# A graph layer gathers each edge row once, copies query columns three groups ahead, and packs its tile numbers

**Profiler page.** How to read it: one execution, slowest core, us unless ns; L and a number is a source line. 1 busy time by engine, 2 the same in 40 slices (tenths; PEclk the granted TensorE clock), 3 DMA queues, 4 the chain that set the end, 5 groups by cost and what they waited for, 6 DMA issues and landing times. The chain is left out here.

```text
span 6888.2 us, 133399 instructions
## 1 busy us (share of the span) xinstructions
PE 5169.2 (75%) x25665; PEld 4137.9 (60%) x25667; DVE 4929.0 (72%) x16285; ACT 3631.2 (53%) x10138; POOL 4063.4 (59%) x4853
## 2 busy tenths in 40 slices
PE   7566666666666665999989777878787777776499
PEld 5355555555555550899955666666666666654398
DVE  5677777777777776333356888988898888878622
ACT  4344444444444444433311788888888888854133
POOL 4677777777777774000011777777777777754122
PEclk9677777777777775999999899999999999987699
DMA  5444444444444447111145888888888888865211
GB/s 146 114 132 132 132 132 132 132 132 132 133 132 131 132 122 231 59 54 55 55 138 182 293 290 287 287 288 286 288 287 289 286 288 287 288 207 188 70 55 46
DMA packets 628917, 1214.11 MB, mean 176 GB/s; under 512 B 107668, under 2 KB 334856, under 8 KB 628582
## 3 DMA queue, kind: packets, MB, share of 16 engines
q0 software_dynamic: 244608, 752.35, 35.6%
q1 hardware_dynamic: 313460, 368.96, 17.8%
q10 hardware_dynamic: 70514, 89.90, 3.8%
HBM read 1074.36 MB, written 136.43 MB: 176 GB/s over the span
## 5 line engine op out<-in xcount | busy, mean ns | idle before, releaser
L655 POOL DMA_INDIRECT e_R<-hq_d,e_idx x1856 | 1767.7, 952 | 557.8 <-issue 544.5
L1683 POOL DMA_INDIRECT h_R<-qv_d,h_idx x1856 | 1756.9, 947 | 555.1 <-issue 519.2
L1734 PE MATMUL h_pA<-h_R,h_OH 128*128 128x256 f32 x3712 | 1024.8, 438 | 493.3 <-ACT h_OH L1783 399.7
L722 PE MATMUL e_pA<-e_R,e_W 128*128 128x256 f32 x3712 | 1275.0, 518 | 0.0
L1734 PEld LDWEIGHTS h_pA<-h_R,h_OH 128*128 128x128 f32 x3712 | 799.4, 221 | 718.3 <-ACT h_OH L1783 388.6
L722 PEld LDWEIGHTS e_pA<-e_R,e_W 128*128 128x128 f32 x3712 | 977.5, 270 | 214.1
L1719 PE MATMUL h_pK<-h_kt,h_OHT 128*128 128x256 f32 x3712 | 846.2, 380 | 23.1 <-DMA h_kt<-k_d 15.2
L1719 PEld LDWEIGHTS h_pK<-h_kt,h_OHT 128*128 128x128 f32 x3712 | 703.6, 190 | 128.1 <-DVE h_prod L1811 17.2
L760 ACT ACTIVATE e_ab<-e_dab 128x8 f32<-128x8 f32 x232 | 48.4, 208 | 1339.2 <-DVE e_dab L871 1339.2
L1783 ACT ACTIVATE h_OH<-h_OH,h_ssum,h_minus 128x128 f32<-128x128 f32 x1856 | 739.3, 480 | 7.8
L1811 DVE TENSOR_TENSOR h_prod<-h_pK,h_R 128x1024 f32<-128x1024 f32 x464 | 560.9, 1221 | 241.3 <-DMA h_R<-qv_d,h_idx 224.2
(11 more groups left out here) (321 smaller groups left out, 8603.9 us busy)
## 6 DMA issues: line engine op xcount, KB each, us to landing
h_kt<-k_d SPq DMA_DIRECT2D x928, 128.0 KB
e_drow<-drow_d SPq DMA_DIRECT2D x232, 256.0 KB
h_drow<-drow_d SPq DMA_DIRECT2D x232, 256.0 KB, 5.7
e_R<-hq_d,e_idx POOLq DMA_INDIRECT x1856
h_R<-qv_d,h_idx POOLq DMA_INDIRECT x1856
x_d<-f_x SPq DMA_DIRECT2D x98, 256.0 KB, 3.0
gxrow<-x_d SPq DMA_DIRECT2D x98, 256.0 KB, 2.6
qv_d<-p_qvk ACTq DMA_DIRECT2D x98, 256.0 KB, 2.1
```

What stands on the lines that cost most here:

```text
L655: g.indirect_dma_start(R[:, r, n // CH, n % CH, :], None, s.hq_d[:, :], bass.IndirectOffsetOnAxis(ap=idx[:, h, u % IRUN, n:n + 1], axis=0) ...
L722: last = pe.matmul(pA[:, u % 2, half, n % 2, :], W[:, u % 2, n * CH + j, :], R[:, u, n, j, 0:D], start=j == 0, stop=j == CH - 1)
L1683: g.indirect_dma_start(R[:, r, n // CH, n % CH, :], None, s.qv_d[:, :], bass.IndirectOffsetOnAxis(ap=idx[:, k, r, n:n + 1], axis=0)).then_ ...
L1734: last = pe.matmul(pA[:, n // 2, n % 2, :], OH[:, u % 2, n * CH + j, :], R[:, u % DEEP, n, j, D:], start=j == 0, stop=j == CH - 1)
```

**Timings so far.**

| what | value |
|---|---|
| median of three runs | 6889.43 us |
| the profiled execution, its own time | 6890.13 us |
| its span in the profile | 6888.2 us |
| TensorE busy | 5169.2 us (75%) |
| VectorE busy | 4929.0 us (72%) |
| ScalarE busy | 3631.2 us (53%) |
| GpSimd busy | 4063.4 us (59%) |
| all gathers of the first edge stage | 1767.7 us busy, 952 ns each, 557.8 us idle before them |
| all gathers of the second edge stage | 1756.9 us busy, 947 ns each, 555.1 us idle before them |

**Computes.**

```python
h = x @ Wv + bv                      # x is layer-normed
q = h @ wq + bq
k = h @ wk + bk
e = q[src] + k[dst]
c = where(e > 0, e, 0.2 * e)
m = segment_max(c, dst)
ex = exp(c - m[dst])
attn = ex / segment_sum(ex, dst)[dst]
out = segment_sum(h[src] * attn[:, None], dst)
```

**Change tried.** Each of the 831 rows is gathered once, into a ring of 24 row slots that is refilled in blocks of four; items find their row by a slot number. SyncE loads the source indices straight from a new input, watches the landings, and frees blocks. ScalarE issues the loads of destinations and segment marks in SyncE's place, and copies each group's query values from the slots into `qcol`, three groups ahead of their use. Two tile numbers and two slot numbers stand in one packed word, four slot numbers in another; VectorE and TensorE unpack them. The table of source indices is stored to DRAM by `item_tables` and loaded again at layer 1, whose code is otherwise the same.

```diff
+RELAY = 4
+TBITS, SBITS = 7, 5
+RBLOCKS = -(-EROWS // RELAY)
+RING0 = 6
+SLOTS0 = RING0 * RELAY
...
+def unpack_tiles(eng, s, b):
+    tiles = []
+    for k in range(GROUP // 2):
+        pair = eng.value_load(s.pair_i[0:1, ds(b * (GROUP // 2) + k, 1)], min_val=0, max_val=2 ** 24 - 1)
+        tiles += [(pair & (2 ** TBITS - 1)).with_bounds(min_val=0, max_val=TILES - 1),
+                  ((pair >> TBITS) & (2 ** TBITS - 1)).with_bounds(min_val=0, max_val=TILES - 1)]
+    return tiles
+
+def unpack_slots(eng, s, b):
+    four = eng.value_load(s.four_i[0:1, ds(b, 1)], min_val=0, max_val=2 ** 20 - 1)
+    return [((four >> (SBITS * n)) & (2 ** SBITS - 1)).with_bounds(min_val=0, max_val=SLOTS0 - 1) for n in range(GROUP)]
...
 item_tables, sync:
+                sp.wait_ge(m_done, IBLOCKS)
+                sp.dma_start(s.src_td[:, :], src_t[:, :, :].rearrange("p i c -> p (i c)")).then_inc(m_keep, 16)
+                sp.wait_ge(m_keep, 16)
 item_tables, vector (cut):
+                link(v.tensor_tensor(row_f[:, :], item_no[:, :], trep[:, :], ALU.subtract))
+                v.tensor_scalar(turn[:, :], row_f[:, :], turn_at[:, 0:1], None, ALU.is_ge).then_inc(m_turn, 1)
...
+                v.scalar_tensor_tensor(s.pair_i, two_s[:, :], float(2 ** (2 * TBITS)), two_t[:, :], ALU.mult, ALU.add)
+                v.scalar_tensor_tensor(s.four_i, two_s[:, 1::2], float(2 ** (2 * SBITS)), two_s[:, 0::2], ALU.mult, ALU.add)
 edges0, buffers:
-        R = sb("e_R", [P, RING, GROUP, CH, D + 1])
-        idx = sb("e_idx", [P, 2, IRUN, COLS], I32)
+        R = sb("e_R", [P, SLOTS0, CH, D + 1])
+        idx = sb("e_idx", [P, 2, SLOTS0, CH], I32)
+        qcol = sb("e_qcol", [P, 2, GROUP, CH])
 edges0, gpsimd:
-                    for n in range(COLS):
-                        g.indirect_dma_start(R[:, r, n // CH, n % CH, :], None, s.hq_d[:, :],
-                                             bass.IndirectOffsetOnAxis(ap=idx[:, h, u % IRUN, n:n + 1], axis=0)
-                                             ).then_inc(m_g[r], 16)
-                turns(g, GROUPS, 2 * IRUN, gather)
+                        g.wait_ge(m_free, 2 * RING0 * i + u - RING0 + 1)
...
+                    for r in range(k * RELAY, (k + 1) * RELAY):
+                        for j in range(CH):
+                            g.indirect_dma_start(R[:, r, j, :], None, s.hq_d[:, :],
+                                                 bass.IndirectOffsetOnAxis(ap=idx[:, cycle, r, j:j + 1], axis=0)
+                                                 ).then_inc(m_g[k], 16)
+                turns(g, RBLOCKS, 2 * RING0, gather)
 edges0, sync:
+                def landed(i, u):
+                    sp.wait_ge(m_g[u % RING0], 16 * CH * RELAY * (2 * i + u // RING0 + 1))
+                    sp.sem_inc(m_ready, RELAY)
...
+                        done = sp.value_load(s.done_i[0:1, ds(freed, 1)], min_val=1, max_val=ITEMS)
+                        sp.wait_ge(m_sum, done)
+                        sp.sem_inc(m_free, 1)
 edges0, tensor:
-                    tiles = load_tiles(nc, s, ENGINE.PE, b)
+                    tiles = unpack_tiles(pe, s, b)
...
-                                             R[:, u, n, j, 0:D], start=j == 0, stop=j == CH - 1)
+                                             R[:, ds(slots[n], 1), j, 0:D], start=j == 0, stop=j == CH - 1)
 edges0, scalar:
+                def copy_queries(i, u):
+                    b = RING * i + u
+                    rows = act.value_load(s.ready_i[0:1, ds(b, 1)], min_val=1, max_val=EROWS)
+                    slots = unpack_slots(act, s, b)
+                    act.wait_ge(m_ready, rows)
+                    for n in range(GROUP):
+                        last = act.copy(qcol[:, u % 2, n:n + 1, :], R[:, ds(slots[n], 1), :, QCOL])
+                    last.then_inc(m_qcol, 1)
                 def step(i, u, left=None):
                     factors(i, u)
                     if left != 0:
                         weights(*after(i, u, RING))
                     rescale(i, u)
+                    if left is None or left > 2:
+                        load(*after(i, u, RING, 3))
+                        copy_queries(*after(i, u, RING, 3))
 edges0, vector:
-                    v.tensor_tensor(z[:, 0, :, :], R[:, u, :, :, QCOL], kS[:, :, :], ALU.add).then_inc(m_v, 1)
+                    v.tensor_tensor(z[:, 0, :, :], qcol[:, u % 2, :, :], kS[:, :, :], ALU.add).then_inc(m_v, 1)
...
-                            tiles.extend(load_tiles(nc, s, ENGINE.DVE, b - 1))
+                            tiles.extend(unpack_tiles(v, s, b - 1))
```

More of the change, by code:

```diff
@@ L46 @@
 PAIRS = GROUP // 2
-IRUN = 4
+RELAY = 4
[3 more added lines that the diff above has]
+SLOTS0 = RING0 * RELAY
+RPAD = -(-EROWS // SLOTS0) * SLOTS0
 HEADS = 8
@@ L181, in _ @@
             v.wait_ge(sem_iota, 3)
-            v.tensor_copy(s.item_no[:, :], s.iota_i[:, :])
             v.tensor_copy(s.iota[:, :], s.iota_i[:, 0:P])
@@ L216, in item_tables @@
         seg = sb("t_seg", [P, 2, EROW + 1], F32)
+        item_no = sb("t_item_no", [P, IPAD], F32)
         trep = sb("t_trep", [P, IPAD], F32)
+        after_row = sb("t_after_row", [P, EROWS], BF16)
+        row_f = sb("t_row_f", [P, IPAD], F32)
+        turn = sb("t_turn", [P, IPAD], BF16)
+        slot_f = sb("t_slot_f", [1, IPAD], F32)
+        two_t, two_s = sb("t_two_t", [1, IPAD // 2], F32), sb("t_two_s", [1, IPAD // 2], F32)
+        turn_at = sb("t_turn_at", [P, 1], F32)
+        src_t = sb("t_src_t", [P, IPAD, CH], I32)
+        done_f = sb("t_done_f", [1, EROWS], F32)
         bc = [ps(f"t_bc{i}", [P, 512]) for i in range(2)]
@@ L226, in item_tables @@
         m_st = [s.sem(f"t_st{u}") for u in (0, 1)]
+        m_keep, m_turn = s.sem("t_keep"), s.sem("t_turn")
         half = EROWS // 2
@@ L256, in _ @@
                     pe.matmul(pt[k][:, :], valid[:, :], step[:, k * 512:(k + 1) * 512], start=True, stop=True)
+                pe.matmul(bc[0][:, 0:half], valid[:, :], after_row[:, 0:half], start=True, stop=True)
+                pe.matmul(bc[1][:, 0:EROWS - half], valid[:, :], after_row[:, half:], start=True, stop=True)
                 for b in range(IBLOCKS):
@@ L259, in _ @@
                 last.then_inc(m_t, 1)
+                pe.wait_ge(m_turn, 1)
+                pe.matmul(pt[0][:, :], valid[:, :], turn[:, 0:512], start=True, stop=True)
+                pe.matmul(pt[1][:, :], valid[:, :], turn[:, 512:], start=True, stop=True).then_inc(m_t, 1)
                 for b in range(IBLOCKS):
@@ L286, in _ @@
                 link = linker(v, m_v, 0)
+                v.tensor_copy(item_no[:, :], s.iota_i[:, :])
                 v.wait_ge(s.m_first, 16)
@@ L289, in _ @@
                 link(v.tensor_scalar(bound[:, :], s.part[:, :], float(P), None, ALU.mult))
+                v.tensor_scalar(turn_at[:, :], s.part[:, :], float(SLOTS0), None, ALU.mult)
                 link(v.tensor_scalar(vcol[:, 0:1], s.part[:, :], 1.0, None, ALU.is_ge))
@@ L299, in _ @@
                 link(v.tensor_tensor(begins[:, :], cnt[:, :], s.part[:, :], ALU.add))
-                link(v.tensor_scalar(step[:, :], s.item_no[:, :], begins[:, 0:1], None, ALU.is_ge))
+                v.tensor_scalar(after_row[:, :], item_no[:, 0:EROWS], cnt[:, 0:1], None, ALU.is_ge)
+                link(v.tensor_scalar(step[:, :], item_no[:, :], begins[:, 0:1], None, ALU.is_ge))
                 v.sem_inc(m_step, 1)
@@ L311, in _ @@
                 link(v.tensor_scalar(tbase[:, :], tcol[:, :], float(P), None, ALU.mult))
-                link(v.tensor_scalar(grow[:, :], s.item_no[:, 0:IPAD:P], s.part[:, 0:1], None, ALU.add))
+                link(v.tensor_scalar(grow[:, :], item_no[:, 0:IPAD:P], s.part[:, 0:1], None, ALU.add))
                 link(v.tensor_tensor(grow[:, :], grow[:, :], tcol[:, :], ALU.subtract))
@@ L316, in _ @@
                 v.tensor_copy(growi[:, :], grow[:, :]).then_inc(m_idx, 1)
-                link(v.memset(seg[:, :, :], 0.0))
+                v.memset(seg[:, :, :], 0.0)
+                v.tensor_tensor(done_f[:, 0:half], item_no[0:1, 0:half], bc[0][0:1, 0:half], ALU.add)
+                link(v.tensor_tensor(done_f[:, half:], item_no[0:1, half:EROWS], bc[1][0:1, 0:EROWS - half], ALU.add))
+                v.tensor_scalar(s.done_i[0:1, 0:EROWS], done_f[:, :], 1.0, None, ALU.add)
+                v.tensor_scalar(s.ready_i, row_f[0:1, GROUP - 1:ITEMS:GROUP], 1.0, None, ALU.add)
+                v.wait_ge(m_t, 2)
+                for k in range(2):
+                    link(v.scalar_tensor_tensor(slot_f[0:1, k * 512:(k + 1) * 512], pt[k][0:1, :], -float(SLOTS0),
+                                                row_f[0:1, k * 512:(k + 1) * 512], ALU.mult, ALU.add))
+                v.scalar_tensor_tensor(two_t[:, :], trep[0:1, 1::2], float(2 ** TBITS), trep[0:1, 0::2], ALU.mult, ALU.add)
+                link(v.scalar_tensor_tensor(two_s[:, :], slot_f[:, 1::2], float(2 ** SBITS), slot_f[:, 0::2], ALU.mult,
+                                            ALU.add))
```

(123 more changed lines are left out.)

**Outcome.** Change in run time: +1.5%.

The changed kernel takes 6991.21 us (median of four runs, 6989.18 to 6992.23) against 6889.05 us; the ratio is 1.0146, 95% interval 1.0128 to 1.0163.

A forecast was written before the change was run, and what follows sets the result against it. It took VectorE, almost balanced with GpSimd's gathers, to bound the first edge stage, so the gain is what VectorE sheds. 6889 - 123 (232 x 0.53 us) + 20 (tables, store, load) = 6786 us, range 6,680 to 6,870.

The forecast's parts named there:

- That the gathers are not the bound: First edge stage: fewer gathers alone would allow about 244 us less, 9.0 us a group, but VectorE runs at nearly 10.
- a slack under 0.1 us a group: VectorE in the first edge stage: its wait for TensorE, the only one a late gather causes, is 7.7 us over 99 groups.
- my sum: Whole kernel: 232 groups x 0.53 us, about 123 us less, plus 20 us of costs, giving 6786 us.
- Packing turns four register loads into two: VectorE ahead of the z addition: packed tile numbers need two register loads and some register arithmetic in place of four loads.
- 0.5 us a group off that gap: VectorE's idle gap of 1.38 us ahead of the z addition: packing was estimated to take 0.5 us a group off it.
- Where the unpacking is done: VectorE's tile numbers: register arithmetic counted with the two loads in the gap of 1.38 us, within the 0.5 us saving.
- ScalarE's room: ScalarE takes two loads, two register loads and four small copies; it waits 5.8 us a group for VectorE, so these should fit.
- 20 us for the longer item tables and their store: Some fifteen vector operations, a 1 MB store waited for, and a 1 MB load ahead of the second projection's weights: 20 us together.
- The strongest way to the other side: VectorE's unpacking, waiting for loads, takes 0.3 us longer than four loads; no gather saving shows; about 6,980 us; slower: 0.11.

**Why the prediction was wrong.**

I forecast 6,786 us, faster by 103; measured were 6,991, slower by 102. The main cause: VectorE sets the pace of the first edge stage, and the change took only 0.16 us a group off the gap with its loads but put register arithmetic between its merges, which made that stretch 0.43 us longer. With that arithmetic alone added to the kernel before, it took 6983.1 instead of 6889.8 us; with VectorE alone reading its tile numbers as before, without that arithmetic, the changed kernel took 6940.4 instead of 6991.2.

- **That the gathers are not the bound: right.** With one gather in eight left out of the kernel before, 287 us of GpSimd's time, it took 6850.6 us, 39 less. I gave VectorE a slack under 0.1 us a group; that run's group is 0.15 us shorter (9.93 against 10.08, from first to last scan). The row behind my slack, 7.7 us over 99 groups, gives 0.08 us, and with 0.5 off the gap that is 0.58; my sum took 0.53 and gives no reason. In the changed kernel GpSimd waits 284 us for free slots.
- **"Packing turns four register loads into two": wrong.** The kernel before read all four numbers with one load instruction, 345 ns at the median; the changed one needs two, of 304 ns. What it does save is two of the four register operations of at least 183 ns that follow the load, one for each loaded word. I had taken the 1.4 us gap for four loads without looking at its instructions.
- **0.5 us a group off that gap: mis-sized.** The stretch from the scan to the addition behind the gap went from 3.25 to 3.09 us, 0.16 less.
- **Where the unpacking is done: the step that turned the sign.** I counted shifts and masks as a small part of the load. They are emitted where a tile number is used: six operations of 45 ns a group stand between the four merges, and the stretch of the merges grew from 2.54 to 2.98 us, 0.43 before rounding. With the longer program VectorE also pauses at more places, for a cause that no run shows. Over 232 groups 0.43 us make 100 us; with the operations alone added to the kernel before it lost 93.
- **ScalarE's room: right for ScalarE, wrong for the kernel.** It took the row loads and copies without being waited for. But it issues the 256 KB load mostly within 1.9 us of the turn of VectorE's loop (the jump back to its start, once in four groups); SyncE had issued it some 7 us ahead. VectorE's stall at the turn went from 3.35 to 3.83 us. With VectorE's tile numbers loaded as before, moving the row loads early again took the turn from 3.88 to 3.21 us and the loss against the kernel before from 50.7 to 17.0 us, so when they are issued was shown to be the cause. The traces also show what is late: the one packet of instructions in each stall starts 1.88 us after the cast that ends VectorE's group, 1.42 before the change and 1.26 with the loads early, and from its start to the scan it is 1.93 to 1.96 us on average in each of these kernels. What holds the packet back while the load runs, no run separated.
- **20 us for the longer item tables and their store: about right, but not taken apart.** The stage starts 10.8 us later, and some 4 us more lie between its end and the second edge stage. Such starts scatter by some microseconds: with the shifts and masks alone added, and nothing changed ahead of it, the first scan came 3.9 us earlier than before.
- **The strongest way to the other side came out in size, and in part by luck.** It had slow unpacking, nothing of the saved gathers and about 6,980 us, and I gave slower a chance of 0.11. But it put the 0.3 us at operations that wait for their loads. The gap with the loads got shorter; the cost came between the merges, and the longer turn was not in it. With VectorE's old loads and the early row loads together the stage is as long as before (2327.8 against 2328.8 us), though one stretch of VectorE's group, up to the factors it hands to ScalarE, is still 0.21 us longer. So that run alone does not price the saved gathers; in the kernel before, 287 us of them were worth 39.

**What to carry to other kernels.**

When two engines run nearly at one rate, price a change by what it does to both, sequencer instructions included: a register operation of 45 ns on the pacing engine, six times a group, with the pauses that came along (93 us when added alone), outweighed 192 saved gathers of 1.26 us on the other. Before calling several scalars "several loads", look at the instructions: one load may fill several registers, each with a price of its own, and arithmetic on a register value may be placed at its use. And when a transfer moves to another engine's queue, ask when it will now be issued, and what else is fetched in that moment.

**What the runs showed of the hardware that I had not expected.**

- The turn of a four-group loop costs VectorE 3.2 to 3.6 us in the kernel before (50 turns in 2,000 us), with one packet in the instruction queue in each of these stalls; the scan starts 1.93 us after the packet does. The Trainium skill (Runtime: NRT & Kernel Launch, Instruction fetch mechanics) says that a taken branch to a target outside the loaded window forces a DMA fetch before execution goes on; the trace agrees, with that packet and the stall.
- In the changed kernel that stall was 4.0 to 5.0 us in the 12 of 47 turns where a 256 KB load was issued less than 0.7 us before it began. The packet of instructions then started 2.43 us after the stall began on average, where it started after 1.42 us before the change.
- Pauses of about 0.35 us with no named releaser, one at a place in a loop of four groups, appeared when register operations were added: ahead of the merges 0.2 us in all in the kernel before, 22.9 us in 61 places with the six operations added. Their cause stays open.
- One load of four registers takes VectorE 345 ns and one load of one register 304 ns at the median, but each word loaded is followed by a register operation of 183 to 210 ns.
